# Expert results weighted before a scatter that adds, in a gated block of two mixture layers

### Which function is being tuned?

```python
x = x + tanh(g_xattn) * xattn(layernorm(x), token_ids, ctx)        # 1 of 4 experts a token
h = layernorm(x)                                                   # 1024 x 256
probs = softmax(h @ router_w.T)                                    # 16 experts
vals, idx = top_k(probs, 4)                                        # w_dense: vals at idx, else 0
for e in range(16):                                                # inner width 176
    moe += w_dense[:, e:e+1] * ((silu(h @ gate_w[e].T) * (h @ up_w[e].T)) @ down_w[e].T)
shared = silu(h @ shared_gate_w.T) * (h @ shared_up_w.T) @ shared_down_w.T   # inner width 704
out = x + tanh(g_ffn) * (moe + sigmoid(h @ se_gate_w.T) * shared)
```

### Which lines change?

The weight of a result is applied where it leaves PSUM: ScalarE's copy to `ysb` gets a scale for each row. Each row's 16 expert weights stand behind the row in `xn_d` (272 numbers a row), so that the gather brings them; VectorE copies the column that the step's expert needs, from a register, into `wrow`. The scatter adds in memory: step j to sum j % 3 of its token in `acc_d`, and it waits until the scatter of step j - 3 has landed. The sums are zeroed by one DMA ahead of the weight loads. There are 5 `ysb` buffers in place of 8. The gathered rows stay in SBUF (`rows`), up to 14 tiles ahead, in space shared with `xT`, `late_w` and `xn` (the tenth gather waits for the last shared block), and SyncE copies a tile from there to the step's buffer; `sorted_d` is gone. All 12 shared blocks stand ahead of the expert steps. At the end 3 x 256 sums a token are loaded and added without weights, on TensorE with the identity in place of diagonal matrices that ScalarE made.

```diff
-RY = 8
-RG = 8
+RY = 5
+A = 3
+ROW = D + 16
...
-    y_d = nc.dram_tensor("y_d", ((NS + T2) * P, D), F32).ap()
+    xn_d = nc.dram_tensor("xn_d", (TOK, ROW), F32).ap()
+    acc_d = nc.dram_tensor("acc_d", ((NT + 1) * P * A, D), F32).ap()
...
+            sp.wait_ge(s_zeros, 1)
+            sp.dma_start(acc_d.rearrange("(r p) d -> p r d", p=P), ysb[:, 0:1, :].to_broadcast([P, (NT + 1) * A, D])).then_inc(s_zeroed, 16)
+            for u in range(11, 15):
                 load_unit(u)
+            sp.wait_ge(s_wtab, 1)
+            sp.dma_start(xn_d.rearrange("(t p) c -> p t c", p=P)[:, :, D:], wtab[:, :, :]).then_inc(s_wst, 16)
...
             for j in range(T2):
+                t = sp.value_load(tile2[0:1, 2, j:j + 1], min_val=0, max_val=NS - 1)
+                if j < NS:
+                    sp.wait_ge(s_gath[j % AHEAD], 16 * (j // AHEAD + 1))
+                if j >= RX:
+                    sp.wait_ge(s_xt, GB + j - RX + 1)
+                sp.dma_start(rows_of(j), rows[:, bass.ds(t, 1), 0:D].rearrange("p o d -> p (o d)")).then_inc(s_row[j % RX], 16)
...
             def sort_tile(t):
-                if t >= RG:
-                    pool.wait_ge(s_sorted[t % RG], 16 * (t // RG))
-                pool.indirect_dma_start(xn[:, t % RG, :], None, xn_d, ...)
+                if t == NT + 1:
+                    pool.wait_ge(s_bo, BLOCKS)
+                if t >= AHEAD:
+                    pool.wait_ge(s_row[(t - AHEAD) % RX], 16 * ((t - AHEAD) // RX + 1))
+                pool.indirect_dma_start(rows[:, row_place(t), :], None, xn_d, ...)
 
             def scatter(j):
                 pool.wait_ge(s_dest, j + 1)
                 pool.wait_ge(s_ysb, j + 1)
-                pool.indirect_dma_start(y_d, ..., ysb[:, j % RY, :], None).then_inc(s_scat[j % RY], 16)
+                if j >= A:
+                    pool.wait_ge(s_scat[j % A], 16 * (j // A))
+                pool.indirect_dma_start(acc_d, ..., ysb[:, j % RY, :], None,
+                                        compute_op=ALU.add).then_inc(s_scat[j % A], 16)
...
             def y_out(j):
                 a.wait_ge(s_mm2, T1 + j + 1)
+                a.wait_ge(s_dest, j + 1)
+                if j == 0:
+                    a.wait_ge(s_zeroed, 16)
                 if j >= RY:
-                    a.wait_ge(s_scat[j % RY], 16 * (j // RY))
-                a.activation(ysb[:, j % RY, :], psY(GB + j), ACT.Copy).then_inc(s_ysb, 1)
+                    a.wait_ge(s_scat[(j - RY) % A], 16 * ((j - RY) // A + 1))
+                a.activation(ysb[:, j % RY, :], psY(GB + j), ACT.Copy, scale=wrow[:, j:j + 1]).then_inc(s_ysb, 1)
...
             def destinations(j):
...
                 t = v.value_load(tile2[0:1, 1, j:j + 1], min_val=0, max_val=NS - 1)
-                v.scalar_tensor_tensor(didx[:, j:j + 1], ...).then_inc(s_dest, 1)
+                v.scalar_tensor_tensor(didx[:, j:j + 1], ...)
+                w = v.value_load(tile2[0:1, 3, j:j + 1], min_val=0, max_val=NS * ROW - 1)
+                if j < NS:
+                    v.wait_ge(s_gath[j % AHEAD], 16 * (j // AHEAD + 1))
+                v.tensor_copy(wrow[:, j:j + 1], rows[:, :, :].rearrange("p t c -> p (t c)")[:, bass.ds(w, 1)]).then_inc(s_dest, 1)
...
 (TensorE, before the expert steps; ScalarE and VectorE likewise)
             block_up(8)
             block_outer(7)
+            block_gate(9)
+            block_up(9)
+            block_outer(8)
+            block_gate(10)
+            block_up(10)
+            block_outer(9)
+            x_transpose(GB)
+            block_gate(11)
             pe.wait_ge(s_et, 1)
             load_expert(T1)
-            x_transpose(GB)
-            block_outer(8)
+            block_outer(10)
             x_transpose(GB + 1)
+            block_outer(11)
...
-                for k in range(TOPK):
-                    mm = pe.matmul(psG[q % 2][:, 0:D], diag[:, q % 2, k, :], fin[:, t, k, :], ...)
+                for k in range(A):
+                    mm = pe.matmul(psG[q % 2][:, 0:D], ident, fin[:, t, k, :], ...)
...
-                for k in range(TOPK):
-                    ins = v.scalar_tensor_tensor(xs[:, t, :], fin[:, t, k, :], wk[:, k, t:t + 1], xs[:, t, :], ALU.mult, ALU.add)
+                for k in range(A):
+                    ins = v.tensor_tensor(xs[:, t, :], fin[:, t, k, :], xs[:, t, :], ALU.add)
```

More of the change, by code:

```diff
@@ L42 @@
 RX = 8
-RY = 8
-RG = 8
+RY = 5
+A = 3
+ROW = D + 16
 AHEAD = 14
-LEAD = 4
 S1 = 6
@@ L63 @@
 BLOCKS = 2 * FB
-PRE = BLOCKS - FB // 2
 SHW = 6 * D // 2
@@ L113, in moe_kernel @@
         W = sb("W", [P, SLOTS, SLOT], F32R)
-        late_w = sb("late_w", [P, 4 * SHW + 2 * LASTW], F32R)
         stage = sb("stage", [P, SB, RAW])
@@ L117, in moe_kernel @@
         xT = sb("xT", [P, NT, 2, KD * P], F32R)
+        late_w = sb("late_w", [P, 4 * SHW + 2 * LASTW], F32R)
         xT1 = at("xT1", [P, 3, 2 * KD * P], here + (NT - 3) * 2 * KD * P * 4)
+        xn = sb("xn", [P, NT, D])
+        sb("row_weights", [P, NS, ROW - D])
+        rows = at("rows", [P, NS, ROW], used[0] - NS * ROW * 4)
         xs = sb("xs", [P, NT, D])
-        xn = sb("xn", [P, NT, D])
         xg = sb("xg", [P, G, D])
@@ L128, in moe_kernel @@
         ysb = sb("ysb", [P, RY, D])
-        ca = sb("ca", [P, P + 1 + T2])
+        ca = sb("ca", [P, P + 2 + T2])
         rraw = sb("rraw", [P, KD, NZ])
@@ L140, in moe_kernel @@
         mask = sb("mask", [P, J1])
-        wk = sb("wk", [P, TOPK, NT])
+        wtab = sb("wtab", [P, NT, E2])
+        wrow = sb("wrow", [P, T2])
         wse = sb("wse", [P, NT])
@@ L149, in moe_kernel @@
         tile1 = sb("tile1", [P, 2, J1], I32)
-        tile2 = sb("tile2", [P, 2, T2], I32)
+        tile2 = sb("tile2", [P, 4, T2], I32)
         ident = ca[:, 0:P]
@@ L191, in moe_kernel @@
         edge = tmp("edge", [P, E2])
-        tm = tmp("tm", [P, 4, T2])
+        tm = tmp("tm", [P, 5, T2])
         tm3 = tmp("tm3", [P, T2, E2 - 1])
@@ L195, in moe_kernel @@
         am = tmp("am", [P, 2, NT // 2, NS], F32R)
-        fin = at("fin", [P, NT, TOPK, D], 0)
-        diag = at("diag", [P, 2, TOPK, P], 4 * SLOT * 4)
+        fin = at("fin", [P, NT, A, D], 0)
         def bank(name):
@@ L234, in moe_kernel @@
         s_dest = sem("destinations_ready")
-        s_gath = [sem(f"tile_gathered{i}") for i in range(RG)]
-        s_sorted = [sem(f"tile_sorted{i}") for i in range(RG)]
+        s_gath = [sem(f"tile_gathered{i}") for i in range(AHEAD)]
         s_row = [sem(f"sorted_rows_in{i}") for i in range(RX)]
-        s_scat = [sem(f"y_scattered{i}") for i in range(RY)]
+        s_scat = [sem(f"y_added{i}") for i in range(A)]
+        s_zeros, s_zeroed = sem("zeros_set"), sem("sums_zeroed")
+        s_wtab, s_wst = sem("weights_ready"), sem("weights_stored")
         s_fin = [sem(f"results_in{i}") for i in range(NT)]
@@ L251, in moe_kernel @@
         s_lgt, s_sub, s_exp = sem("logits_done"), sem("logits_shifted"), sem("exp_done")
-        s_diag, s_sum = sem("diagonals_ready"), sem("results_summed")
+        s_sum = sem("results_summed")
         s_comb = sem("combined")
@@ L277, in x_at, with row_place @@
             return [GB + n + 2 - T1] if second(n + 2) else []
+        def row_place(t):
+            return (t + NS - NT - 1) % NS
         def rows_of(j):
@@ L351, in wait_slot_free @@
             if e in (11, 12):
-                eng.wait_ge(s_bo, PRE)
+                eng.wait_ge(s_bo, FB + FB // 2)
             if e >= SLOTS:
@@ L371, in store_normed @@
                     sp.wait_ge(s_xn, t + 1)
-                    sp.dma_start(xn_d[t * P:(t + 1) * P, :], xn[:, t, :]).then_inc(s_xnd, 16)
+                    sp.dma_start(xn_d[t * P:(t + 1) * P, 0:D], xn[:, t, :]).then_inc(s_xnd, 16)
             def keep_residual(t):
@@ L376, in keep_residual @@
                 sp.dma_start(xs[:, t, :], xn[:, t, :]).then_inc(s_xs[t], 16)
+            later = {12: 19, 14: 20, 16: 21, 18: 22, 21: 23}
             sp.dma_start(tsb[:, :], tok).then_inc(s_tok, 16)
@@ L399, in _ @@
             store_normed(5, 8)
-            for u in range(11, 19):
+            sp.wait_ge(s_zeros, 1)
+            sp.dma_start(acc_d.rearrange("(r p) d -> p r d", p=P), ysb[:, 0:1, :].to_broadcast([P, (NT + 1) * A, D])).then_inc(s_zeroed, 16)
+            for u in range(11, 15):
                 load_unit(u)
[L403 to L408, removed]
@@ L410, in _ @@
-            for t in range(LEAD):
-                store_sorted(t)
+            sp.wait_ge(s_wtab, 1)
+            sp.dma_start(xn_d.rearrange("(t p) c -> p t c", p=P)[:, :, D:], wtab[:, :, :]).then_inc(s_wst, 16)
+            for u in range(15, 19):
+                load_unit(u)
+            sp.wait_ge(s_bg, FB)
             sp.wait_ge(s_et, 1)
             for j in range(T2):
+                t = sp.value_load(tile2[0:1, 2, j:j + 1], min_val=0, max_val=NS - 1)
[4 more added lines that the diff above has]
+                sp.dma_start(rows_of(j), rows[:, bass.ds(t, 1), 0:D].rearrange("p o d -> p (o d)")).then_inc(s_row[j % RX], 16)
```

(118 more changed lines are left out.)

2 lines of the change are left out of this document (removed).

### What does the profiler show before the change?

One profiled execution on the slowest core, in us unless ns is written; L12 is line 12 of the kernel. 1 busy time (PEld: TensorE's weight loads), 2 busy tenths in 40 slices (PEclk: granted clock), 3 DMA queues, 4 the chain that ended last, 5 costly groups with the idle time before them and its releaser, 6 DMA issues.

```text
span 257.3 us, 5382 instructions
## 1 busy us (share of the span) xinstructions
PE 211.1 (82%) x1279; PEld 186.0 (72%) x1279; DVE 175.0 (68%) x542; ACT 130.6 (51%) x340; POOL 140.1 (54%) x146
## 2 busy tenths in 40 slices
PE   1366999889996998779958996999999999997810
PEld 1354777667885896568947995999999999887610
DVE  0753667883889889959936876677877767534950
ACT  3305657533964341138825774567668566535300
POOL 0578266260675458771775777776545445520470
PEclk9995999997799999999995998899999999999975
DMA  5836213264064224687698768976554311249520
GB/s 164 318 95 210 84 32 128 60 225 152 14 203 172 101 97 139 182 229 229 212 280 261 231 169 314 311 227 205 173 167 138 121 66 61 71 152 361 238 101 21
DMA packets 23597, 43.17 MB, mean 168 GB/s; under 512 B 4016, under 2 KB 16304, under 8 KB 23568
## 3 DMA queue, kind: packets, MB, share of 16 engines
q1 hardware_dynamic: 19008, 30.37, 36.7%
q0 software_dynamic: 4560, 12.46, 14.9%
HBM read 29.32 MB, written 12.45 MB: 162 GB/s over the span
## 4 chain that ended last, share of the span: by engine, by line
PE 36%; DVE 27%; DMA 10%; POOL 10%; issue 8%; ACT 3%; DVEq 2%; SPq 1%; ACTq 0%; POOLq 0%
DMA xn<-xn_d,gidx 4%; PE psG L756 4%; PE psG L758 3%; PE psG L757 3%; POOL xn L441 3%; POOL out L500 2%; DMA xg<-sorted_d 2%; PE psX L719 2%; PE psH L767 2%; DVE xs L1104 2%; DMA stage<-units 2%; PE psY L790 2%; POOL y_d L458 2%; DVE psG L1112 2%; PE psX L720 2%
## 5 line engine op out<-in xcount | busy, mean ns | idle before, releaser
L458 POOL DMA_INDIRECT y_d<-ysb,didx x47 | 49.0, 1043 | 38.5 <-DVE didx L1289 28.7
L453 POOL DMA_INDIRECT xn<-xn_d,gidx x32 | 31.4, 980 | 9.6 <-issue 9.3
L1074 DVE TENSOR_TENSOR hid<-act,psG 128x176 f32<-128x176 f32 (+1 forms) x58 | 20.2, 349 | 21.9 <-ACT act L544 21.4
L447 POOL TENSOR_TENSOR W<-stage,W 128x256 fp32r<-128x256 f32 (+1 forms) x24 | 24.7, 1059 | 18.7 <-ACT W L522 18.7
L756 PE MATMUL psG<-W,xT 128*128 x94 | 31.5, 335 | 0.0
L758 PE MATMUL psG<-W,xT 128*128 x94 | 31.1, 331 | 0.0
L757 PE MATMUL psG<-W,xT 128*128 x94 | 31.0, 329 | 0.0
L1064 DVE TENSOR_TENSOR xT<-psX,xT 128x256 fp32r<-128x256 f32 x55 | 23.3, 424 | 8.6 <-ACT xT L537 7.2
L544 ACT ACTIVATE act<-psG 128x176 f32<-128x176 f32 (+1 forms) x58 | 18.9, 326 | 19.4 <-PE psG L758 18.8
L537 ACT ACTIVATE xT<-psX 128x256 fp32r<-128x256 f32 x55 | 20.9, 380 | 9.5 <-PE psX L720 9.2
L571 ACT ACTIVATE ysb<-psY 128x256 f32<-128x256 f32 x47 | 18.1, 385 | 9.7 <-PE psY L794 8.5
(11 more groups left out here) (198 smaller groups left out, 644.9 us busy)
## 6 DMA issues: line engine op xcount, KB each, us to landing
stage<-units SPq DMA_DIRECT2D x16, 608.0 KB, 3.9
sorted_d<-xn SPq DMA_DIRECT2D x32, 128.0 KB, 2.9
fin<-y_d SPq DMA_DIRECT2D x8, 512.0 KB, 7.5
xg<-sorted_d SPq DMA_DIRECT2D x24, 128.0 KB, 3.1
xT<-sorted_d SPq DMA_DIRECT2D x23, 128.0 KB, 2.7
stage<-shared_w SPq DMA_DIRECT2D x5, 384.0 KB, 4.7
cw<-ctx_w SPq DMA_DIRECT2D x2, 512.0 KB, 6.9
xs<-xn SPq DMA_DIRECT2D x8, 128.0 KB, 2.1
```

The source lines that it names most:

```text
L447: ins = pool.tensor_tensor(dst, src, f32(hi), ALU.subtract)
L453: pool.indirect_dma_start(xn[:, t % RG, :], None, xn_d, bass.IndirectOffsetOnAxis(ap=gidx2[:, t:t + 1], axis=0)).then_inc(s_gath[t % RG], 16)
L458: pool.indirect_dma_start(y_d, bass.IndirectOffsetOnAxis(ap=didx[:, j:j + 1], axis=0), ysb[:, j % RY, :], None).then_inc(s_scat[j % RY], 16)
L1074: v.tensor_tensor(hid[:, u, 0:width], act[:, u, 0:width], psG[u][:, up:up + width], ALU.mult).then_inc(s_hid, 1)
```

### How long did it take before?

| what | before |
|---|---|
| time, median of 3 | 258.72 us |
| time of the profiled execution | 259.41 us |
| its span in the profile | 257.3 us |
| TensorE matmul busy | 211.1 us (82%), 1279 instructions |
| TensorE weight load busy | 186.0 us (72%) |
| VectorE busy | 175.0 us (68%), 542 |
| ScalarE busy | 130.6 us (51%), 340 |
| GpSimd busy | 140.1 us (54%), 146 |
| moved by DMA | 43.17 MB, mean 168 GB/s |

### Did it help?

The kernel now needs 7.5% more time.

The changed kernel takes 276.65 us (median of 4 runs, 275.4 to 279.6) against 258.8 us before, so 18 us have to be explained. The ratio on record is 1.0749, 95% interval 1.0661 to 1.0837 (the two medians by themselves give 1.069). The ratio goes by the fast runs alone, and the profiled execution is not one of them: it is the slowest of the four (279.6 us, span 277.7 us), so that up to 3 us of what its trace shows are its own.

The account below looks back on a forecast made before the run. TensorE was taken to bound the kernel before only in the later half of the expert steps, GpSimd's beat setting the pace between 140 and 160 us. 258.7 + 9.5 + 1 - 7 - 6.3 = 255.9 us; range 247 to 270.

Parts of the forecast that it names:

- GpSimd's beat: Expert steps: a gather and a scatter in turn on GpSimd, 1.28 us each, 2.56 us the pair; 4.5 us lost to it.
- the price of an adding scatter is its landing: Output sums: a landing of 3.0 us and about 1 us for the addition; the gather-scatter pair stays at 2.56 us.
- the steps start 9.5 us later with all blocks ahead: Blocks 9 to 11, 10.8 us of TensorE behind the steps, move ahead and fill about a microsecond of waits.
- the steps gain 7 us: 47 expert steps at 2.0 us, 5 us to fill, 4.5 us lost to the beat: 103.5 instead of 112.4 us.
- the tail gains 6.3 us: From the steps' end to the first output scatter: 10.4 us instead of 16.7; the eight output scatters stay.
- The strongest way to slower: Expert steps: an accumulating scatter lands in 6 us rather than 4, three sums allow a step each 2.4 us; about 268 us.

### Why was the prediction wrong?

The prediction was 256 us, a little faster; the kernel takes 276.65 us, and 270 was the upper end of the range. The main cause is the issue time of the scatters that add, that is, the time for which one holds GpSimd, which issues it. The prediction let GpSimd's beat stand as it was, 2.56 us for a gather and a scatter, and charged the addition to the landing alone (1 us at the end; 6 us of landing in its slow case). In the traces a plain scatter holds GpSimd 0.97 to 0.99 us and an adding one mostly 1.55 to 1.59 us. The 47 scatters hold it 74.7 us, and 46.7 us where the addition alone is left out: 28 us more, in a queue that then has hardly a gap from the tenth gather at 131.0 us to the last scatter's end at 252.3 us. With the addition alone left out the kernel took 265.35 us, 11.3 us less. It is not 28, because the plain scatters had left the queue about a microsecond idle at most steps behind the last gather. With plain scatters and 0.46 us of useless work on GpSimd before each of them the kernel took 275.19 us: a nearly equal load on that queue (3.05 us a pair, 3.18 with the addition) brings 9.8 us of the loss back without any addition.

Between the forecast and the profiled execution of the changed kernel lie 23 us: by the times of ScalarE's first and last copy of a result, 14 of them are in the steps (forecast 7.0 us shorter, measured 7.1 longer), 5.6 in their start (10.5 later forecast, 16.1 measured) and 3.5 in the tail (6.3 shorter forecast, 2.8 measured).

Point by point:

- **That the price of an adding scatter is its landing.** This step failed. The landing itself was no longer than predicted: the loads of the sums, which wait for all scatters, started 4.0 us after the last scatter did (2.6 us before), and the prediction had 4. Nor was it what GpSimd waited for: it stood still for the scatter three steps back for 1.4 us in all. ScalarE did wait 17.6 us for landings, but because five buffers fill when the queue behind them is late: it waited 0.2 us with plain scatters, and 15.9 us with plain scatters and the useless work. The kernel before, with eight buffers, no such order and no wait of ScalarE for a landing, also took 6.9 us longer for its steps once its scatters added (111.2 against 104.3 us from the first result's copy to the last's; ScalarE's waits for weight loads grew by 3.0 us there, and how much of the 6.9 that makes is not shown). The Trainium skill, "DMA: Bandwidth & Descriptors", section "Anatomy of one DMA — SWDGE (gpsimd) path", calls the making of descriptors "small, variable" beside a fixed cost that is mostly completion latency; no row here splits GpSimd's time for a scatter, but as a whole it is 0.97 us and 1.55 us for 128 rows, and it is what bounded; the measurement decides.
- **That the steps start 9.5 us later with all blocks ahead.** Right for the blocks: with them moved in the kernel before, and nothing else, the first result came 9.8 us later. The whole change delays it by 13.7 us in the run without the addition. The other 4 us lie in the routing: the order of the rows is known at 98.8 us there, and at 94.8 us with the blocks alone. From VectorE's first instruction of the routing to that order passed 29.3 us before, 33.2 us in the changed kernel and 31.4 us with the zeroing behind the weight loads. So the 3.4 MB of zeros, behind which ScalarE waited 3.4 us for a weight load, cost 1.7 us (1.8 by the medians; the prediction had 1). The other 2.1 us fit the weights, which VectorE now computes among the rounds that order the rows (four instructions, 2.3 us from the first's start to the last's end); this was not tried by itself.
- **That the steps gain 7 us.** Without the addition they gained 3.2 us (104.3 to 101.1), with it they lost 7.1. Rows were indeed there in time, as foreseen: TensorE's waits for rows during the steps, 3.4 us before, are gone. But the beat of the GpSimd queue was charged too low even with plain scatters: the eighteen pairs of a scatter and a gather took 48.2 us, 12 us more than eighteen steps of 2.0 us, where the prediction allowed 4.5 us for the beat and 5 us to fill.
- **That the tail gains 6.3 us.** From the last product to the first output scatter passed 11.6 us instead of 16.6, so 5 of it came. But before, the three blocks had covered the loads of the results: all eight outputs then followed each other in 9.1 us. Now the second output waits for its load, and they take 12.7 us. Net 2.8 us, and 3.1 us where only the blocks were moved. Work that looks like a delay at the end was also hiding loads.
- **The strongest way to slower** named the right instruction and the wrong place: a landing of 6 us, which would allow a step each 2.4 us and make 268 us. The steps did come each 2.4 us (111.4 us for 46), but by GpSimd's time for each scatter and not by the landing, so the agreement is luck.

The blocks cost 8.1 us by themselves (266.78 us) and the addition 11.3 us where it was left out; the kernel before with these two parts alone took 277.72 us, so the remaining parts come to about nothing in sum. The two also meet: rows kept in SBUF share their space with the shared network's weights, so the tenth gather waits for the last block, and GpSimd stands idle for 18.3 us just before the stretch in which it is the bound.

### What carries over to other kernels?

Price an indirect DMA at both ends: how long it lands, and how long it holds the engine that issues it. Where that engine issues something for every step, add up its queue from the moment it can start; if the sum comes near the length of the stage, 0.6 us more an instruction is lost as far as it exceeds the gaps that the queue had. Here 28 us more of issue cost 11.3 us of time. Work moved out of a tail is only a gain if what it had covered there, such as loads, is not left bare.

### What was not expected of the hardware?

Adding changes what GpSimd hands out: the packets of its queue rise from 4560 to 9072, 96 for each of the 47 scatters, in the changed kernel as in the kernel before with adding scatters, and are 4560 again without the addition. The queue's 95 indirect transfers (47 scatters, 32 gathers of rows, 8 of inputs and 8 stores of the output) would have 48 packets each if they share the 4560 evenly; by this estimate an adding scatter has three times the packets of a plain one. Part 3 of the page of the changed kernel, and of the changed kernel without the addition:

```profile
q0 software_dynamic: 9072, 12.72, 27.3%
```

```profile
q0 software_dynamic: 4560, 12.72, 15.5%
```

The bytes are the same, the share of the DMA engines' time is not. The memory counters show no read of the destination either: 22.37 MB read with the addition and 22.37 MB without. That the longer issue comes from the larger number of packets is likely by these numbers, but no run here separates the two. The Trainium skill, "DMA: Bandwidth & Descriptors", section "SWDGE vs HWDGE vs iDMA", says that an accumulating DMA can only be issued from GpSimd, whose software writes the descriptors; the runs show no other way, and none was tried.
